# Channel attention scored in pairs of 32-row products, with one masked copy per batch

## What was changed

A 32-row slice of partitions holds exactly the four heads of one unit. The mask becomes 128x4 instead of 128x16, and one GpSimd product per batch (128x512) serves all four units: unit j reads rows 32j to 32j+31 of it. The score product of a unit becomes a 32-row one, placed at rows 32j of the array. Units go in pairs: both score products are issued together once both exponentials of the pair before last are done (two of the four banks), VectorE takes both maxima one behind the other, and the other work is slotted between pairs. The preparation of the mask takes 11 short GpSimd operations instead of 5. The number of exponentials, maxima and small products stays. Renamings are left out below.

```diff
     (xn_ready, xnT_psum, xnT_ready, q_psum, k_psum, v_psum, q_ready, k_ready, v_ready, vmask_ready, s_psum, max_ready,
      p_ready, r_steps, qpad_ready, av_psum, x_done) = p.plan(
         xn_ready=G, xnT_psum=1, xnT_ready=1, q_psum=1, k_psum=1, v_psum=1, q_ready=1, k_ready=1, v_ready=1,
-        kmask_ready=UNITS, s_psum=UNITS, max_ready=UNITS, p_ready=UNITS, reciprocal_steps=G, qpad_ready=G, av_psum=G, x_done=1)
+        kmask_ready=G, s_psum=UNITS, max_ready=UNITS, p_ready=UNITS, reciprocal_steps=G, qpad_ready=G, av_psum=G, x_done=1)
     prep, = p.plan(stage_prepared=0)
...
-        qT, k, vv = t("qT", [128, 2, GT]), t("k", [128, 2, GT]), t("v", [128, 2, GT])
-        vmask, qpad = t("vmask", [128, 2, QUADS, PER * S]), t("qpad", [128, 2, H * 32])
+        qT, kk, vv = t("qT", [128, 2, GT]), t("k", [128, 2, GT]), t("v", [128, 2, GT])
+        vmask, qpad = t("vmask", [128, 2, PER * S]), t("qpad", [128, 2, H * 32])
...
-        temperature = t("temperature", [128, H])
+        temperature = t("temperature", [128, PER])
         def prepare(pool):
             then = Chain(pool, prep)
             then(nc.gpsimd.memset(qpad[:], 0.0))
 
             then(nc.gpsimd.memset(temperature[:], 1.0))
-            then(nc.gpsimd.affine_select(out=temperature[:], in_=temperature[:], compare_op=ALU.is_ge, fill=0.0, base=0,
-                                         pattern=[[-HD, H]], channel_multiplier=1))
-            then(nc.gpsimd.affine_select(out=temperature[:], in_=temperature[:], compare_op=ALU.is_ge, fill=0.0,
-                                         base=HD - 1, pattern=[[HD, H]], channel_multiplier=-1))
-            then(nc.gpsimd.tensor_tensor(temperature[:], temperature[:], w["L2_attn_temp"][:].to_broadcast([128, H]), ALU.mult))
+            for j in range(QUADS):
+                rows = temperature[32 * j:32 * j + 32, :]
+                then(nc.gpsimd.affine_select(out=rows, in_=rows, compare_op=ALU.is_ge, fill=0.0, base=0,
+                                             pattern=[[-HD, PER]], channel_multiplier=1))
+                then(nc.gpsimd.affine_select(out=rows, in_=rows, compare_op=ALU.is_ge, fill=0.0, base=HD - 1,
+                                             pattern=[[HD, PER]], channel_multiplier=-1))
+            then(nc.gpsimd.tensor_tensor(temperature[:], temperature[:], w["L2_attn_temp"][:].to_broadcast([128, PER]), ALU.mult))
 
         norm_rows(p, name, gpsimd=prepare)
-        prep.base += 5
-        AFTER = 4
+        prep.base += 11
+        PAIRS = UNITS // 2
 
...
             def _(pool):
-                def units(g, a, steps, first, last):
-                    for u in range(steps):
-                        b, j = u // 4, u % 4
-                        if u == 0:
+                def batches(g, a, steps, first, last):
+                    for b in range(steps):
+                        if b == 0:
                             pool.wait_ge(*v_ready.at(g, 1))
-                        if not (first and u < 8):
-                            pool.wait_ge(*s_psum.at(g, u - 7))
-                        nc.gpsimd.tensor_tensor(vmask[:, b % 2, j].rearrange("p (c k) -> p c k", c=PER),
+                        if not (first and b < 2):
+                            pool.wait_ge(*s_psum.at(g, 4 * b - 4))
+                        nc.gpsimd.tensor_tensor(vmask[:, b % 2].rearrange("p (c k) -> p c k", c=PER),
                                                 vv[:, a, batch(b)].unsqueeze(1).to_broadcast([128, PER, S]),
-                                                temperature[:, PER * j:PER * j + PER].unsqueeze(2).to_broadcast([128, PER, S]),
+                                                temperature[:].unsqueeze(2).to_broadcast([128, PER, S]),
                                                 ALU.mult).then_inc(vmask_ready.sem, 1)
-                all_groups(pool, units)
+                all_groups(pool, batches, G)
 
             @block.tensor
             def _(pe):
                 mm = nc.tensor.matmul
 
-                def scores(g, a, u, first):
-                    b, j = u // 4, u % 4
-                    pe.wait_ge(*vmask_ready.at(g, u + 1))
-                    if u == 0:
+                def scores(g, a, k, first):
+
+
+                    b = k // 2
+                    if k % 2 == 0:
+                        pe.wait_ge(*vmask_ready.at(g, b + 1))
+                    if k == 0:
                         pe.wait_ge(*k_ready.at(g, 1))
-                    if not (first and u < 4):
-                        pe.wait_ge(*p_ready.at(g, u - 3))
-                    mm(S_BANK[j][:], lhsT=k[:, a, batch(b)], rhs=vmask[:, b % 2, j], start=True, stop=True).then_inc(s_psum.sem, 1)
+                    if not (first and k < 2):
+                        pe.wait_ge(*p_ready.at(g, 2 * k - 2))
+                    for j in (2 * (k % 2), 2 * (k % 2) + 1):
+                        part = slice(32 * j, 32 * j + 32)
+                        mm(S_BANK[j][:], lhsT=kk[part, a, batch(b)], rhs=vmask[part, b % 2, :], start=True, stop=True,
+                           tile_position=(32 * j, 0)).then_inc(s_psum.sem, 1)
 
                 def values(g, b, first):
                     pe.wait_ge(*qpad_ready.at(g, b + 1))
@@ -2435,23 +2442,22 @@
                         pe.wait_ge(*k_ready.at(g, 1))
                         mm(M_BANK[:], lhsT=w["L2_attn_Wq"][:], rhs=xnT[:], start=True, stop=True).then_inc(q_psum.sem, 1)
 
-                def units(g, a, steps, first, last):
+                def pairs(g, a, steps, first, last):
                     if first:
                         for step in range(4):
                             front(g, a, step)
-                    for u in range(steps or AFTER):
+                    for k in range(steps or 2):
                         if steps:
-                            scores(g, a, u, first)
-                        if u % 4 == 2 and not (first and u < 6):
-                            h, ha, hu = before(g, a, u, 6)
-                            values(h, hu // 4, first)
+                            scores(g, a, k, first)
+                        if k % 2 == 1 and not (first and k < 3):
+                            h, ha, hk = before(g, a, k, 3, PAIRS)
+                            values(h, hk // 2, first)
                         if not last:
-                            if u == 5:
+                            if k == 2:
                                 pe.wait_ge(*q_ready.at(g, 1))
-                            for step, at in enumerate((5, 7, 9, 11)):
-                                if u == at:
-                                    front(g + 1, 1 - a, step)
-                all_groups(pe, units)
+                            if 2 <= k < 6:
+                                front(g + 1, 1 - a, k - 2)
+                all_groups(pe, pairs, PAIRS)
 
             @block.scalar
             def _(act):
...
-                def units(g, a, steps, first, last):
+                def pairs(g, a, steps, first, last):
                     if first:
                         start(g)
-                    for u in range(steps):
-                        b, j = u // 4, u % 4
-                        act.wait_ge(*max_ready.at(g, u + 1))
-                        if j == 0 and not (first and b < 2):
-                            act.wait_ge(*av_psum.at(g, b - 1))
-                        for c in range(PER):
-                            h = 4 * j + c
-                            done = nc.scalar.activation(probs[:, b % 2, j, batch(c)], S_BANK[j][:, batch(c)], ACT.Exp,
-                                                        bias=nmax[:, b, h:h + 1], accum_out=rsum[:, b, h:h + 1])
-                        done.then_inc(p_ready.sem, 1)
-                        if u == 4 and not last:
+                    for k in range(steps):
+                        for u in (2 * k, 2 * k + 1):
+                            b, j = u // 4, u % 4
+                            act.wait_ge(*max_ready.at(g, u + 1))
+                            if j == 0 and not (first and b < 2):
+                                act.wait_ge(*av_psum.at(g, b - 1))
+                            for c in range(PER):
+                                h = 4 * j + c
+                                done = nc.scalar.activation(probs[:, b % 2, j, batch(c)], S_BANK[j][:, batch(c)], ACT.Exp,
+                                                            bias=nmax[:, b, h:h + 1], accum_out=rsum[:, b, h:h + 1])
+                            done.then_inc(p_ready.sem, 1)
+                        if k == 1 and not last:
                             start(g + 1)
-                all_groups(act, units)
+                all_groups(act, pairs, PAIRS)
 
...
-                def units(g, a, steps, first, last):
+                def pairs(g, a, steps, first, last):
                     if first:
                         for step in range(4):
                             front(g, a, step)
-                    for u in range(steps or AFTER):
-                        if steps:
```

(21 more changed lines are left out.)

## The program it belongs to

```python
def _L2_attn_ref(x, Wq, bq, Wk, bk, Wv, bv, temperature):
    # d = 128, h = 16 heads, dh = 8, t = 128
    q = (x @ Wq + bq).reshape(b, h, dh, t)
    k = (x @ Wk + bk).reshape(b, h, dh, t)
    v = (x @ Wv + bv).reshape(b, h, dh, t)
    attn = jnp.einsum('bhdt,bhds->bhts', k, v) * temperature
    attn = jax.nn.softmax(attn, axis=-1)
    out = jnp.einsum('bhdt,bhts->bhds', q, attn)
    return out.reshape(b, t, d)
...
    x = x + _L2_attn_ref(_layernorm(x, axis=-1), L2_attn_Wq, ..., L2_attn_temperature)
```

## Baseline

| what | value |
|---|---|
| time, median of 3 | 2717.61 us (2712.31 to 2722.14) |
| the profiled execution | 2717.35 us, span 2715.6 us |
| busy share of the whole span | PE 80%, DVE 76%, ACT 57%, POOL 27% |
| first and last start of an exponential of this block | 1467.8 and 1666.8 us |
| exponentials (L2473) | 512 |
| score products (L2407) | 256 records for 128 units |
| row maxima (L2516) | 128, mean 686 ns |
| masked products on GpSimd (L2390) | 128, mean 1044 ns, 130.8 us busy |
| the 16 products of `values` for one batch (L2416) | 1.08 us in 32 records |
| row sums' reciprocal and scaled q (L2487, L2493) | 0.24 us and 0.34 to 0.54 us |
| sum into x and statistics of a group (L2523, L390) | 0.68 us and 1.00 us |

### Profiler output for the unedited kernel

How to read it: one execution, slowest core, us unless ns; L and a number is a source line. 1 busy time by engine, 2 the same in 40 slices (tenths; PEclk the granted TensorE clock), 3 DMA queues, 4 the chain that set the end, 5 groups by cost and what they waited for, 6 DMA issues and landing times. The chain is left out here.

```text
span 2715.6 us, 58012 instructions
## 1 busy us (share of the span) xinstructions
PE 2174.2 (80%) x16812; PEld 1390.2 (51%) x16812; DVE 2070.9 (76%) x6508; ACT 1549.9 (57%) x6701; POOL 723.4 (27%) x1042
## 2 busy tenths in 40 slices
PE   5999899989998976367804887999886988799935
PEld 2555455547775555257702443555443555466624
DVE  6888799988886768844735776888797999588777
ACT  4777566663333422033404997777546888466657
POOL 2111322310000000675766664111143222000022
PEclk9999899999998977578956998999987899899967
DMA  6400000000000004166711000000000000000000
GB/s 197 151 1 1 25 25 24 24 1 1 0 0 1 1 24 163 44 197 210 216 61 58 2 1 16 17 16 16 1 1 1 2 1 1 28 21 15 0 8 24
DMA packets 58490, 108.42 MB, mean 40 GB/s; under 512 B 11728, under 2 KB 15376, under 8 KB 58000
## 3 DMA queue, kind: packets, MB, share of 16 engines
q1 hardware_dynamic: 40848, 72.28, 8.0%
q0 software_dynamic: 8192, 16.79, 2.1%
q10 hardware_dynamic: 9216, 16.78, 1.6%
HBM read 61.77 MB, written 44.04 MB: 39 GB/s over the span
## 5 line engine op out<-in xcount | busy, mean ns | idle before, releaser
L741 ACT ACTIVATE L0x_probs<-bank,L0x_nmax 128x128 f32<-128x128 f32 x512 | 179.8, 377 | 86.5 <-DVE L0x_nmax L769 85.7
L741 ACT ACTIVATE L0a_probs<-bank,L0a_nmax 128x128 f32<-128x128 f32 x512 | 179.8, 378 | 61.0 <-DVE L0a_nmax L775 56.6
L741 ACT ACTIVATE L2x_probs<-bank,L2x_nmax 128x128 f32<-128x128 f32 x512 | 179.8, 378 | 58.4 <-DVE L2x_nmax L775 56.0
L1126 ACT ACTIVATE L3a_probs<-L3a_scored,L3a_nmax 128x128 f32<-128x128 f32 x512 | 197.5, 389 | 21.3 <-POOL L3a_nmax L963 13.5
L2473 ACT ACTIVATE L2a_probs<-bank,L2a_nmax 128x128 f32<-128x128 f32 x512 | 179.7, 424 | 24.1 <-DVE L2a_nmax L2516 18.7
L2390 POOL TENSOR_TENSOR L2a_vmask<-L2a_v,L2a_temperature 128x512 f32<-128x512 f32 x128 | 130.8, 1044 | 70.5 <-PE bank L2407 63.6
L1394 ACT ACTIVATE L0f_relu<-bank 128x512 f32<-128x512 f32 x128 | 75.7, 597 | 120.6 <-PE bank L1348 120.6
L1689 POOL DMA_INDIRECT slot_x<-L1f_xn_all,L1f_rows x128 | 123.6, 966 | 78.4 <-DVE L1f_rows L1905 39.7
L1699 POOL DMA_INDIRECT L1f_got<-slot_y,L1f_rows x128 | 122.3, 956 | 67.8 <-issue 37.5
L1357 PEld LDWEIGHTS bank<-w_L_ffn_W,L0f_h 128*128 128x128 f32 x1024 | 124.1, 192 | 29.7 <-issue 29.7
L2772 ACT ACTIVATE L3x_probs<-bank,L3x_nmax 128x128 f32<-128x128 f32 x256 | 90.8, 376 | 81.2 <-DVE L3x_nmax L2815 81.2
(11 more groups left out here) (678 smaller groups left out, 6189.5 us busy)
## 6 DMA issues: line engine op xcount, KB each, us to landing
slot_x<-zeros SPq DMA_DIRECT2D x64, 256.0 KB, 3.4
L1f_x_in<-slot_x SPq DMA_DIRECT2D x64, 256.0 KB, 3.6
slot_y<-L1f_y ACTq DMA_DIRECT2D x64, 256.0 KB, 2.9
L1f_keys_w<-L_ffn_keys SPq DMA_DIRECT2D x8, 512.0 KB, 9.5
L1f_values_w<-L_ffn_values SPq DMA_DIRECT2D x8, 512.0 KB, 10.2
x_res<-x SPq DMA_DIRECT2D x4, 512.0 KB, 5.8
w_L_ffn_W<-L_ffn_W SPq DMA_DIRECT2D x2, 1024.0 KB, 6.0
L0x_ctxT<-ctx_T SPq DMA_DIRECT2D x8, 256.0 KB, 2.9
```

The source lines that it names most:

```text
L741: done = nc.scalar.activation(probs[:, u % 4, batch(c)], S_BANK[j][:, batch(c)], ACT.Exp, bias=nmax[:, b, h:h + 1], accum_out=rsum[:, b, h ...
L1126: done = nc.scalar.activation(probs[:, u % 4, batch(c)], scored[:, u % 4, batch(c)], ACT.Exp, bias=nmax[:, b, h:h + 1], accum_out=rsum[:, ...
```

## A guess before measuring

ScalarE was taken to bound the block, leaving about 17 us idle; less 6 us for coarser buffering and 1 us for preparation gave 10 us, taken as 8 since some issue stays: 2709 us, range 2697 to 2725 us.

## Timing with the edit

Change in run time: +0.68%.

| | before | after |
|---|---|---|
| time, median of 9 | 2715.51 us (2712.31 to 2722.14) | 2734.43 us (2721.28 to 2744.74) |
| ratio, 95% interval | | 1.0068 (1.0048 to 1.0087) |
| the profiled execution, and its span | 2717.35 us, 2715.6 us | 2738.47 us, 2736.6 us |
| first to last start of an exponential of the block | 1467.8 to 1666.8: 199.0 us | 1461.9 to 1689.5: 227.6 us |
| mean granted clock of the whole run | 0.893 | 0.868 |

The kernel is slower by 19 us in the medians. In the two profiled executions the block costs 28.6 us more; the after kernel was 5.9 us earlier at its first exponential and 1.7 us shorter behind its last, which makes the 21.0 us between the spans. The earlier start is not a gain of the change: four more kernels with the same preparation and the same single masked copy started their first exponential between 1464.1 and 1469.8 us.

What follows compares the result with a forecast made beforehand.

Steps and rivals of the forecast that it cites:

- ScalarE is the limit, with a floor of about 182 us: Middle of the block: 512 exponentials 0.35 us apart (179 us) plus 3.5 us of xnT copies, against 199 us.
- TensorE would be relieved by 48 us: Block's score products: a pair takes 1.13 us instead of 1.88 us; over 64 pairs 48 us less on TensorE.
- the coarser buffering fits, barely: Last exponential of a pair to next use of its banks: 2.3 to 2.5 us, against 2.8 us of exponentials.
- scaled q, the sum into x and the statistics: Slot 2 of a group: this work comes before the next maxima, 3.3 us in all, partly covered by the xnT copy.
- GpSimd's 100 us are off the path: Masked products fall from 128 to 32, 100 us less on GpSimd, claimed not to shorten the block.
- The other side: Most pairs miss 0.3 us of slack, or the clock falls as TensorE works less: 2729 us; slower by over 0.3%: 0.14.

## Looking back

### Why the prediction was wrong

**The cause.** The kernel became 19 us slower (ratio 1.0068, 1.0048 to 1.0087) because TensorE's granted clock fell to half for most of the changed block. From the first to the last exponential the mean clock went from 1.00 to 0.62 and the block from 199.0 to 227.6 us. Two added products of 128 rows per pair of score products, which compute nothing that is used, took the clock to 0.89 and the block to 203.0 us, everything else unchanged, and the kernel's ratio to 1.0024 (1.0006 to 1.0042). With the order by pairs kept and 128-row score products put back, the clock was 0.99 and the block 194.0 us. With 32-row products alone, in the order of before, the clock was 0.51 and the block 288.3 us. So it is the row slice of the score products that lets the clock fall, and not the order of the work. The single masked copy per batch went with the slice in every run, but in the changed kernel none of TensorE's waits between 1468 and 1690 us ended with that copy.

**That ScalarE is the limit, with a floor of about 182 us: right.** ScalarE was busy for 184.9 us before and 185.5 us after in that stretch. The change took nothing from it, and what moved was its idle time: its waits for maxima went from 8.7 to 33.4 us (without the one wait at the block's start).

**That TensorE would be relieved by 48 us: the step that failed.** The prediction took 1.13 us for a pair of 32-row products from the next block, against 1.88 us for two products of 128 rows, and put 64 such savings into the time without a change of clock. The 1.13 us is real, and it occurs in the changed kernel too, at full clock. The Trainium skill's page "TensorEngine Tiling (Array Packing)", under "Theoretical Speedup", gives up to 4 times the speed where one dimension is 32 or less; the trace has 1.7 times for two such products (1.13 us against 1.88 us). But the rate holds only at the clock at which it was read. In the block that lent the number, TensorE also transposes the probabilities and adds a bias by 128-row products, and it was busy for 9.22 of 10 us around that row at a clock of 1.00:

```profile
1790.00:1800.00 10.00, 9.22 (x102) 5.02 (x100) 9.96 (x23) 8.43 (x46) 0.00 (x0) 1.00 0.00 0
```

In the changed block nothing filled the time that was freed: in a stretch at full clock TensorE was busy for 4.36 of 8 us. That the 128-row products keep the clock up in the other block is argued from this, and no run took them out there. At half clock the pair takes 2.08 us, more than the 1.88 us it replaced, and projections and `values` nearly double as well (2.08 for 1.05, 1.94 for 1.08 us). TensorE's busy time in the block rose from 170.8 to 195.4 us where a fall was forecast.

**That the coarser buffering fits, barely: right at full clock only.** The sum was 0.3 + 1.13 + 0.17 + 0.69 = 2.3 us from the release of a pair of banks to the first maximum, against 2.8 us of exponentials. In a stretch of the changed kernel at full clock ScalarE is busy for 8.00 of 8 us, so it did fit there, and the pair order with 128-row products took 5.0 us less for the block than the kernel before. One part of the working was too high: scaled q, the sum into x and the statistics were put at 3.3 us together, where their durations add up to 2.3 to 2.5 us, and in the pair order with 128-row products 2.4 us passed between the maxima before and behind them. At half clock the same sum is 0.3 + 2.08 + 0.17 + 0.69 = 3.2 us. It misses by 0.4 us in each pair, and where `values` and a projection follow, TensorE alone has 2.08 + 1.94 + 2.08 = 6.1 us to do in a slot of 2.8 us.

**That GpSimd's 100 us are off the path: right.** Its products fell from 128 to 32 and its busy time in the block from 123.7 to 30.7 us. In the kernel before, TensorE waited for them for only 4.1 us in all. With GpSimd's old work put back beside the pair order the block was the shortest of all, 194.0 us.

**The other side was named and given too little.** The prediction said that the clock might fall once TensorE works less, or that the slack might be missed, priced both by the slack, at 0.3 us in each of 64 pairs (2729 us), and gave slower a chance of 0.14. The mechanism was the right one; that 2729 us comes near the measured time is luck, since no row at half clock stood behind the price. The outcome, 2734 us, is above the range of 2697 to 2725 us. The evidence against so low a chance stood in the rows: TensorE busy for 144.6 of 165 us at full clock, and 0.75 us of each 1.88 us about to be taken out with nothing put in. A third reason came out only with the runs: with 32-row score products the clock stays at half even where TensorE is recorded as busy without a break, for 22.00 of 22 us in one stretch.

**What stays open.** Why the clock stays down with 32-row products is not settled. That fewer rows count for less is the reading that the 22 us at half clock suggest, but the run made to test it does not: two added products of 32 rows per pair left the kernel's ratio at 1.0079 (1.0062 to 1.0096), and in every second pair they ran beside the score products and added no time to TensorE, so that their rows and their time cannot be told apart. What the pairs of 32-row products are worth at full clock with no added work was not measured. With two added products ScalarE is busy for 19.81 of 20 us in a stretch at full clock, which is close to no idle time, but with four, at a mean clock of 0.98, the block took 200.7 us, perhaps since the added work then delays the useful one. The after kernel's times also scatter more (2721 to 2745 us, against 2712 to 2722 us before); the shortest execution had a mean clock of 0.874 and the longest 0.863, so they differ in how long the clock was down.

### What to carry to other kernels

Before relieving TensorE where it runs at full clock and is not the limit, ask what keeps the clock up: a duration taken from another block holds only if that block's clock is kept here too. Products over a slice of the rows saved time here when they overlapped (1.13 us for 1.88 us), and at the same time worked against the clock. The block in which they run at full clock has 128-row work beside them, which makes such a place the first to try. Compare the granted clock of the stretch before and after. When only the order of the work was to be improved, change the order alone: here the block was then 5.0 us shorter (kernel ratio 0.9986, 0.9971 to 1.0), while with the row slice it was 28.6 us longer.

### What the runs showed of the hardware

- The granted clock does not follow TensorE's recorded busy time alone. With 32-row score products it stayed at half while TensorE was busy for 22.00 of 22 us; with 128-row ones it was full while TensorE was busy for 144.6 of 165 us.
- Products at different rows of the array can run at the same time though they have nothing to do with each other: two bf16 products at rows 0 to 31 ran beside two fp32 score products at rows 64 to 127 and delayed the next product by nothing (1.06 us from the pair to the next product, 1.05 us without them).
- With score products of 32 rows issued one by one the mean clock was 0.51 over 288 us, while TensorE was busy for 251 us of it. The step to half clock is not a transient of the start of a block.
- Work that nobody reads can shorten a block: with two bf16 products of 128x512 per pair, 128 in all, it took 24.6 us less in the profiled executions, and the kernel's ratio went from 1.0068 to 1.0024.
